# Starting an odd batch's first attention inside the even batch's trailing units

### What does this kernel compute?

```python
def _L0_attn_ref(x, ...):                      # 16 heads of 8 channels
    q, k, v = x @ Wq.T + bq, x @ Wk.T + bk, x @ Wv.T + bv
    q, k = rmsnorm(q, norm_q_w), rmsnorm(k, norm_k_w)
    attn = softmax(einsum('bqhd,bkhd->bhqk', q, k) * scale)
    out = einsum('bhqk,bkhd->bqhd', attn, v).reshape(B, S, D)
    return out @ Wo.T + bo

x = layernorm(x + _L0_attn_ref(x, ...))        # "l0"
x = layernorm(x + _L0_ffn_ref(x, ...))         # "ffn": attention whose values and outputs go through experts
x = layernorm(x + _L1_attn_ref(x, ...))        # "gla": gated linear attention
x = layernorm(x + _L1_ffn_ref(x, ...))         # "moe": 8 experts, 2 taken
```

### Which lines change?

The trunk's first 19 units (`EARLY`, the first group's maxima and their turn into rows) of an odd batch become a generator of their own, `l0(..., lead=True)`. `with_lead` steps it inside the even batch's `l0`, in the 19 units from the one on which the even batch has no scores left to make. The odd `l0` then starts at unit 19. The trunk gets four units more at its end (`TURNS`): a group's outputs are turned and normalised in units 1 and 3 of the group after it, in bank `A2`, which also holds the value products, and no longer in `A1` or `B7`. The transposed scores of the first `l0` use three banks in place of two, those of the third `l0` (beside `moe`) two in place of one. The weights in `PACE` are new. In the following diff unchanged lines are mostly left out.

```diff
 LEAD = SLOTS + 8
+TURN_AT, NORM_AT, TURNS = 1, 3, 4
+L0_UNITS = LEAD + GROUPS * SLOTS + TURNS
+EARLY = SLOTS
 RING_A = 7
...
-PER_PAIR = dict(chan_in=16, next_in=16, ve_in=16, oe_in=16, w1_in=16, w2_in=16)
+PER_PAIR = dict(chan_in=16, next_in=16, ve_in=16, oe_in=16, w1_in=16, w2_in=16, lead_link=3)
...
 PRELUDE = 6
+LEAD_FROM = 2 * PRELUDE + 4 + GROUPS * SLOTS
...
 UNIT_TIMES = dict(
-    l0=[0.3] * (2 * PRELUDE) + [5.0] * 4 + [1.04] * LEAD + [0.99] * (GROUPS * SLOTS) + [1.01] * (2 + LN_UNITS),
-    l0_odd=[1.04] * LEAD + [0.99] * (GROUPS * SLOTS) + [1.01] * (2 + LN_UNITS),
+    l0=[0.3] * (2 * PRELUDE) + [5.0] * 4 + [1.04] * LEAD + [0.99] * (GROUPS * SLOTS + TURNS) + [1.01] * (2 + LN_UNITS),
+    l0_odd=[1.04] * (LEAD - EARLY) + [0.99] * (GROUPS * SLOTS + TURNS) + [1.01] * (2 + LN_UNITS),
     ffn=[1] + [1.09] * (len(PROJ) + 1) + [0.86] * (T * EF) + [0.5] * 2 + [t for u in range(STEPS) for t in step_times(u)]
...
 PACE = {
-    ("l0_odd", "ffn"): (0.8721, [(27, 0.980), (38, 1.067), (38, 1.000), (7, 0.997)],
-        [(10, 1.000), (32, 1.148), (99, 1.000)]),
-    ("gla", "ffn"): (0.8583, [(3, 0.917), (21, 1.000), (1, 1.146), (49, 1.000)],
-        [(1, 1.254), (43, 1.000), (24, 1.305), (68, 1.000), (5, 1.081)]),
-    ("gla", "moe"): (0.9471, [(3, 1.431), (10, 1.050), (11, 1.080), (1, 0.804), (16, 0.998), (20, 0.711), (13, 1.000)],
-        [(3, 1.048), (32, 0.891), (35, 1.000), (5, 1.327)]),
-    ("l0", "moe"): (1.0019, [(12, 1.018), (4, 1.303), (27, 1.116), (38, 0.985), (38, 1.088), (7, 0.717)],
-        [(3, 0.906), (32, 2.327), (32, 1.000), (3, 0.643), (5, 1.000)]),
+    ("l0_odd", "ffn"): (0.9486, [(8, 1.676), (82, 1.000), (5, 1.001)],
+        [(1, 0.975), (9, 1.125), (16, 1.000), (16, 0.613), (2, 0.796), (92, 1.000), (5, 1.403)]),
+    ("gla", "ffn"): (1.0547, [(3, 1.000), (10, 1.667), (11, 1.105), (1, 1.600), (16, 0.928), (20, 1.000), (8, 0.685), (5, 0.898)],
+        [(1, 1.294), (9, 1.246), (16, 1.000), (16, 0.413), (2, 0.538), (24, 1.093), (22, 1.000), (22, 3.272), (24, 1.000), (5, 2.371)]),
+    ("gla", "moe"): (0.9321, [(3, 1.719), (10, 1.138), (11, 1.861), (1, 1.109), (16, 0.832), (20, 1.037), (8, 1.097), (5, 1.263)],
+        [(3, 0.717), (16, 0.905), (16, 1.149), (16, 0.936), (16, 0.737), (3, 0.448), (5, 1.809)]),
+    ("l0", "moe"): (0.9146, [(12, 0.974), (4, 1.000), (27, 0.994), (20, 1.270), (20, 1.267), (20, 0.384), (20, 1.423), (2, 1.137), (5, 1.000)],
+        [(3, 0.959), (16, 1.219), (16, 1.051), (16, 0.991), (16, 0.703), (3, 1.387), (5, 1.692)]),
 }
...
+def with_lead(even, lead):
+    for u, _ in enumerate(even):
+        if LEAD_FROM <= u < LEAD_FROM + EARLY:
+            next(lead)
+        yield
+    assert u + 1 == len(UNIT_TIMES["l0"]) and next(lead, None) is None
 def two_by_two(eng, pairs, l0, ffn, gla, moe):
-    alone("l0", l0((0, 0), first=True))
+    alone("l0", with_lead(l0((0, 0), first=True), l0((0, 1), first=True, lead=True)))
     with eng.Fori(0, pairs) as p:
...
         with eng.If(p < pairs - 1):
-            side_by_side("l0", l0((0, 2)), "moe", moe((0, 1), refill=True))
+            side_by_side("l0", with_lead(l0((0, 2)), l0((0, 3), lead=True)), "moe", moe((0, 1), refill=True))
     alone("moe", moe((pairs - 1, 1)))
...
-            def l0(batch, first=False):
+            def l0(batch, first=False, lead=False):
...
                     yield from waits(4)
-                else:
+                elif not lead:
                     load_tokens(at, par, b)
-                for u in range(GROUPS * SLOTS + LEAD):
+                for u in its_units(batch, lead):
                     g, i = divmod(u, SLOTS)
...
                     yield
+                if lead:
+                    return
                 if par == 0:
...
                 return B3 + n % 3, n - 2
+            if batch[1] == 3:
+                return A0, n
             if batch[1] == 2:
-                return (A0, B7)[n % 2], n - 1
+                return ((A0, B7)[n % 2], n - 1) if u < LEAD - 1 else (A0, n)
             return (A0 + n % 2, n - 1) if u < LEAD - 1 else (A0, n)
-        def st_bank(first, j):
-            return ((A1, B6)[j % 2], j - 1) if first else (A1, j)
-        def turn_bank(first):
-            return B7 if first else A1
+        def st_bank(batch, first, j):
+            if batch[1] == 2:
+                return (A1, B7)[j % 2], j - 1
+            return ((A1, B6, B7)[j % 3], j - 2) if first else (A1, j)
...
-            def l0(batch, first=False):
+            def l0(batch, first=False, lead=False):
                 at, par = counter(batch), batch[1] % 2
+                if lead:
+                    yield from waits(EARLY)
+                    return
                 pool.wait_ge(s["tok_in"], at("tok_in", 16))
...
-            def l0(batch, first=False):
+            def l0(batch, first=False, lead=False):
                 at, par = counter(batch), batch[1] % 2
-                class_a_free(pe, "l0", batch)
+                if not lead:
+                    class_a_free(pe, "l0", batch)
...
                     yield
-                else:
+                elif lead:
+                    pe.wait_ge(s["m_rows"], counter((batch[0], batch[1] - 1))("m_rows", GROUPS))
                     pe.wait_ge(s["stack_a"], at("stack_a", 16 * 3))
-                for u in range(LEAD + GROUPS * SLOTS):
+                for u in its_units(batch, lead):
                     g, i = divmod(u, SLOTS)
...
                         j = g * GROUP * T + min(i, GROUP * T)
-                        if i == 0:
+                        if i == 0 and g < GROUPS:
                             pe.wait_ge(m_in[g], at(f"m_in{g}", 16))
-                            if g and not first:
-                                pe.wait_ge(s["o_norm"], at("o_norm", g))
-                        if i < GROUP * T:
+                        if i < GROUP * T and g < GROUPS:
                             h, kt = GROUP * g + i % GROUP, i // GROUP
-                            to, gone = st_bank(first, j)
+                            to, gone = st_bank(batch, first, j)
                             if gone > 0:
...
                                stack[0:STACK_ROWS, 0, h, :]).then_inc(s["st_out"], 1)
-                        if i > GROUP and i % GROUP == 1:
+                        if i > GROUP and i % GROUP == 1 and g < GROUPS:
...
                             if kt == 0 and g:
-                                pe.wait_ge(s["o_sb"], at("o_sb", g))
+                                pe.wait_ge(s["o_norm"], at("o_norm", g))
                             for hh in range(GROUP):
...
                                    start=(kt == 0), stop=(kt == T - 1)).then_inc(s["pv"], 1)
-                        if i == SLOTS - 1:
-                            pe.wait_ge(s["o_sb"], at("o_sb", g + 1))
-                            if g and first:
-                                pe.wait_ge(s["o_norm"], at("o_norm", g))
-                            turn_tiles(bank[turn_bank(first)], lambda t: tiles_a[:, 4 + g % 2, t * P:(t + 1) * P]).then_inc(s["o_t"], 1)
-                    yield
+                        if i == TURN_AT and g:
+                            pe.wait_ge(s["o_sb"], at("o_sb", g))
+                            turn_tiles(bank[A2], lambda t: tiles_a[:, 4 + (g - 1) % 2, t * P:(t + 1) * P]).then_inc(s["o_t"], 1)
+                    yield
+                if lead:
+                    return
                 if first:
...
                 pe.wait_ge(s["o_norm"], at("o_norm", GROUPS))
+                if par == 0:
+                    pe.wait_ge(s["m_rows"], counter(following(batch))("m_rows", 1))
                 turn_tiles(bank[A0], lambda t: heads_out[:, t, :]).then_inc(s["at_t"], 1)
...
-            def l0(batch, first=False):
+            def l0(batch, first=False, lead=False):
                 at, par = counter(batch), batch[1] % 2
-                class_a_free(act, "l0", batch)
+                if not lead:
+                    class_a_free(act, "l0", batch)
...
                     yield from waits(4)
-                for u in range(LEAD + GROUPS * SLOTS):
+                for u in its_units(batch, lead):
                     if u >= LEAD:
...
                         j = g * GROUP * T + i
-                        if i < GROUP * T:
+                        if i < GROUP * T and g < GROUPS:
...
                                 act.wait_ge(s["pv"], at("pv", j - RING_A + 1))
-                            act.activation(probs_a[:, j % RING_A, :], bank[st_bank(first, j)[0]][:], ACT.Exp).then_inc(s["st_exp"], 1)
-                        if i == GROUP * T + 1:
+                            act.activation(probs_a[:, j % RING_A, :], bank[st_bank(batch, first, j)[0]][:], ACT.Exp).then_inc(s["st_exp"], 1)
+                        if i == GROUP * T + 1 and g < GROUPS:
...
                     yield
+                if lead:
+                    return
                 if first:
...
-            def l0(batch, first=False):
+            def l0(batch, first=False, lead=False):
```

(16 more changed lines are left out.)

### What does the profiler show before the change?

The page is one execution under the profiler, slowest core; times in us unless marked ns, Lnnn a source line. Parts: engine busy times, 40 slices in busy tenths (PEclk is TensorE's granted clock), DMA queues, the critical chain, the costliest instruction groups (busy, mean ns, idle before and its releaser), DMA issues.

```text
span 1252.4 us, 17158 instructions
## 1 busy us (share of the span) xinstructions
PE 1103.7 (88%) x4696; PEld 536.9 (43%) x4696; DVE 744.2 (59%) x1759; ACT 517.5 (41%) x1069; POOL 29.5 (2%) x31
## 2 busy tenths in 40 slices
PE   3886999998989989977879869999979999899797
PEld 1122434543356644643323333354433665456442
DVE  4863966535687656756754258664439866476512
ACT  3264246552324415224356531656440443242243
POOL 2000000000000000000000000000001000000000
PEclk8698999998999999997999979999999999899898
DMA  3514000000010010004200140000000100100000
GB/s 108 173 61 159 2 2 3 2 2 0 1 68 2 2 68 1 1 18 117 79 21 1 50 160 2 2 1 2 2 1 16 53 1 1 68 1 1 11 1 9
DMA packets 18818, 39.73 MB, mean 32 GB/s; under 512 B 3430, under 2 KB 15462, under 8 KB 17110
## 3 DMA queue, kind: packets, MB, share of 16 engines
q1 hardware_dynamic: 18716, 38.51, 9.8%
HBM read 30.91 MB, written 7.59 MB: 31 GB/s over the span
## 4 chain that ended last, share of the span: by engine, by line
PE 75%; DVE 10%; issue 6%; ACT 5%; DMA 3%; DVEq 0%; SPq 0%; ACTq 0%
PE bank L583 69%; DVE m_tok L1305 3%; PE bank L770 3%; PE bank L588 3%; ACT probs_a L993 2%; DMA experts<-w_in 1%; DVE vals L1385 1%; DMA k_scr<-probs_a 1%; DVE x_tok L1238 1%; DMA region<-k_scr 1%; DVE tiles_b L1431 1%; ACT tiles_a L997 0%; ACT f_q L1029 0%; DVE tiles_b L1643 0%; ACT tiles_b L1161 0%
## 5 line engine op out<-in xcount | busy, mean ns | idle before, releaser
L583 PE MATMUL bank<-region 128*128 128x128 f32 (+3 forms) x1120 | 258.6, 337 | 49.1 <-ACT probs_a L993 14.7
L1305 DVE TENSOR_REDUCE m_tok<-bank 128x1 f32<-128x512 f32 x256 | 168.9, 684 | 92.2 <-PE bank L583 91.5
L583 PEld LDWEIGHTS bank<-region 128*128 128x128 f32 (+2 forms) x1120 | 124.2, 149 | 228.8 <-DVE m_tok L1305 72.4
L993 ACT ACTIVATE probs_a<-bank 128x512 f32<-128x512 f32 x256 | 149.7, 596 | 171.4 <-PE bank L583 170.7
L1154 ACT ACTIVATE probs_b<-bank,b1c 128x512 f32<-128x512 f32 x128 | 88.0, 688 | 144.6 <-PE bank L583 144.6
L1431 DVE TENSOR_TENSOR tiles_b<-bank,tiles_b 128x512 f32<-128x512 f32 x128 | 88.3, 690 | 94.1 <-PE bank L583 93.5
L583 PE MATMUL bank<-probs_b,experts 128*128 128x512 f32 x256 | 133.7, 604 | 8.8 <-DMA region<-k_scr 6.7
L583 PE MATMUL bank<-tiles_b,experts 128*128 128x512 f32 x256 | 136.4, 614 | 0.1
L583 PE MATMUL bank<-x_chan,experts 128*128 128x512 f32 x256 | 136.1, 615 | 0.0
L583 PE MATMUL bank<-experts,x_chan 128*128 128x512 f32 x256 | 123.0, 604 | 2.0 <-DVE vals L1385 1.5
L1064 ACT ACTIVATE p_ring<-p_ring,f_negmax 128x128 f32<-128x128 f32 (+3 forms) x128 | 71.5, 559 | 81.8 <-DVE f_negmax L1404 80.9
(11 more groups left out here) (214 smaller groups left out, 1131.2 us busy)
## 6 DMA issues: line engine op xcount, KB each, us to landing
experts<-w_in SPq DMA_DIRECT2D x4, 2048.0 KB, 8.0
experts<-ve_in SPq DMA_DIRECT2D x2, 2048.0 KB, 7.7
experts<-oe_in SPq DMA_DIRECT2D x2, 2048.0 KB, 12.4
region<-q_scr SPq DMA_DIRECT2D x4, 864.0 KB
region<-k_scr SPq DMA_DIRECT2D x4, 864.0 KB
k_scr<-probs_a SPq DMA_DIRECT2D x6, 384.0 KB, 4.2
k_scr<-p_ring SPq DMA_DIRECT2D x6, 384.0 KB, 12.6
region<-q_scr SPq DMA_DIRECT2D x4, 288.0 KB
```

The source lines that it names most:

```text
L583: return pe.matmul(o, lhsT=l, rhs=r, start=start, stop=stop, skip_group_check=True)
L993: act.activation(probs_a[:, j % RING_A, :], bank[st_bank(first, j)[0]][:], ACT.Exp).then_inc(s["st_exp"], 1)
L1305: dve.tensor_reduce(m_tok[:, n:n + 1], bank[s_bank(batch, first, u, n)[0]][:], AX.X, ALU.max).then_inc(s["s_max"], 1)
```

### How fast was the old version?

| | |
|---|---|
| time, median of 3 | 1257.35 us (1256.41 to 1259.36) |
| the profiled execution's own time | 1254.14 us |
| its span | 1252.4 us |
| PE busy | 1103.7 us (88%) |
| DVE busy | 744.2 us (59%) |
| ACT busy | 517.5 us (41%) |
| chain of work that ended last | PE 75%, DVE 10%, issue 6%, ACT 5%, DMA 3% |
| row maxima on DVE (L1305) | 256, 168.9 us, 684 ns each |
| exponentials on ACT (L993) | 256, 149.7 us, 596 ns each |

### Faster or slower?

New time over old: 0.9936, so faster.

The changed kernel took 1247.72 us (median of 12 runs, 1244.92 to 1254.95), against 1256.42 us (12 runs, 1254.06 to 1262.56) for the kernel before beside it. The ratio is 0.9936, 95% interval 0.9913 to 0.9958: 0.64% faster, 8.0 us by the ratio. The profiled execution took 1245.5 us, its span is 1243.7 us.

A forecast was written before the change was run, and what follows sets the result against it. The prediction took PE to bound the odd attention beside ffn, with DVE close behind. Its terms, -12.6 + 1.5 + 4.5 - 3, sum to about -10 us, giving 1247 us, with a range of 1237 to 1257 us.

The forecast's parts named there:

- the four terms of the sum: Over the whole kernel: -12.6 odd attentions, +1.5 first attention, +4.5 beside moe, -3 banks and turning; about -10 us.
- the credit for the banks: All attentions: a second transposed-score bank and turned outputs not holding their bank remove short PE/ACT alternations; -3 us.
- The odd stages: -12.6 us forecast: Odd attention beside ffn: 16 score matmuls at 0.39 us leave each PE-bound stage, 6.3 us each, 12.6 us for two.
- The first attention: +1.5 us forecast: First attention, running alone: about 6 us of PE are free over some 23 us for moved work; 1.5 us charged.
- Beside moe: +4.5 us forecast: Trailing units beside moe: PE busy 18.5 of 20 us, so little is free; 4.5 of the 6.3 us charged.
- The rival: a transfer still under way when the odd attention starts: Before each odd attention: late stack transfer also holds up ffn some 6 us per pair; part of 1264 us; slower: 0.12.

### Why the prediction came out as it did

**Outcome.** The forecast was 1247 us and the measured time 1247.72 us, ratio 0.9936. Two of the four terms of the sum came out close in the stages they named, but the mechanism behind the largest holds only under some merge lists, the sum had no term for the new lists, and the credit for the banks was not found. That the total fits to 1 us is in part luck.

**The main cause** is that the two odd stages shrank by 11.7 us, from 386.9 to 375.2, after the odd batch's first 19 units had left them, under merge lists weighted anew for it; the trailing part beside moe gave 4.1 us of that back. It takes all the parts: with only the added banks for the transposed scores taken away (one in place of two beside moe, two in place of three in the first attention; "fewer score banks" below) the kernel was slower than before (1265.86 us, ratio 1.0046), and so it was with only the move undone (1266.58 us, 1.0052), or with the weights of before (1269.17 us, 1.0083). Six kernels that all turn the outputs in the new way and have the added banks, as ratios to the kernel before:

| | weights of before, the four added units weigh nothing | weights of before, the added units weighted | new lists |
|---|---|---|---|
| 19 units in the odd stage | 1.0001 [0.9972, 1.0029] | 1.0137 [1.0094, 1.0179] | 1.0052 [1.0024, 1.0079] |
| 19 units in the even trailing part | 1.0083 [1.0052, 1.0115] | 1.0060 [1.0035, 1.0085] | 0.9936 [0.9913, 0.9958] |

The move costs 0.8% in the first column and brings 0.8% in the second and 1.2% in the third. No column is the move alone: the merge goes by shares of a stage's total, so what is left of the odd attention is spread anew over ffn when 19 of its units leave. Its unit 27 comes behind 31 units of ffn before and behind 11 in the lower left kernel, behind 46 in the upper right and behind 17 in the changed one (worked out from the kernels' own merge function). The upper right kernel also runs lists made for the moved work, so the 1.2% is an upper reading; against the best kernel without the move the gain is 0.65%. Whether lists weighted anew for the kernel without the move would gain as much was not tried, and stays open.

**The odd stages: -12.6 us forecast, -11.7 measured (-4.2 and -7.5).** The prediction took 16 score matmuls at 0.39 us out of each stage, at whose head PE was 97% busy (94% over the whole stage), and let the stage shrink by that. In the two stages together PE's busy time fell from 364.1 to 350.3 us, by 13.8, and its idle time rose from 22.8 to 24.9. That is the mechanism as forecast, and a second trace of the same order, of the kernel with fewer score banks, has 376.5 us. What the prediction took for granted, and what failed, is that the rest closes up whatever the order. With the same work moved and the weights of before, the two stages took 390.1 us, against 386.3 without the move and 375.2 in the changed kernel: PE was busy for 359.1 us and idle for 31.0. The instructions are those of the changed kernel in another order, so the work that left was paid back as 6.1 us more idle time and 8.8 us more busy time than there. In the three columns of the table the two stages together changed by +3.8, -18.1 and -27.6 us with the move, and in none by the 12.6 us of the sum. A matmul's record lengthens at the lower granted clock: two matmuls of 512 columns in f32 were recorded as 1.91 us where the granted clock was 0.50, in the kernel with fewer score banks, and as 1.02 us where it was 1.00, in the changed kernel. How much of the 8.8 us is the clock and how much overlap lost between neighbours wasn't separated, nor which waits the new list removes.

**The first attention: +1.5 us forecast, -0.3 measured.** That PE's and DVE's idle time would take up the moved work is what the trace shows at 80 to 100 us: PE busy 14.8 us before and 16.9 after, DVE 7.4 and 16.1. Over all kernels of this study the stage took 116.6 to 120.2 us without the moved work (four traces) and 117.3 to 124.8 with it (five), so a cost of a few us can't be excluded.

**Beside moe: +4.5 us forecast, +4.1 measured, by compensation.** PE's busy time rose by only 2.6 us there and its idle time by 1.5, which is no more than the longer gap at the loop's edge (7.2 to 8.9). But the moved work costs more than 4.1: under the old lists it added 6.8 us (168.0 to 174.8), under the new ones 11.2 us (159.6 to 170.8), and with the old turning and a single bank 9.2 us. New list and second bank give the difference back: 166.7 us before, 159.6 us with both and without the moved work. With a single bank there for the transposed scores (and two in the first attention) the changed kernel's stage took 183.0 us and the whole kernel 1265.86 us. All these are single traces of a stage.

**Banks and turning: -3 us forecast, no gain of their own found.** The prediction credited them with shorter alternations between PE and ACT over all attentions. Alone, in the order of before, they gave a ratio of 1.0001, an interval of 3.6 us to either side, odd stages of 193.4 and 192.9 us against 194.2 and 192.7, and a stage beside moe of 168.0 us against 166.7. A gain of 3 us lies just inside the interval, but no stage shows it. Their worth is another one: with the move and the new lists, the changed kernel loses 12.2 us beside moe without the second bank. The total fit all the same since the other stages gave 0.8 us net, in place of this credit, and the first attention came out 1.8 us better.

**The rival: a transfer still under way when the odd attention starts.** The odd attention now needs at once the `stack` rows of its other twelve heads. The prediction named a late transfer of them as part of the way to 1264 us and charged nothing, since the new list seemed to put the stack ahead of the large `experts` loads. It does: its last part is issued at 707.9 us, the experts' first at 714.5. PE's gap before the second pair grew all the same, from 7.2 to 8.9 us. Over all kernels it was 5.4 us without the move and with the stack ahead, 7.2 to 7.7 without the move and with the stack behind (three kernels), 8.8 and 8.9 with the move and the stack ahead, 11.3 to 13.5 with the move and the stack behind (three kernels). So the move adds 3 to 6 us to the gap, and a stack issued behind the experts adds 2 to 5 us, 2 of them even where nothing needs it at once; a wait for its landing is not shown, and the trace puts these gaps down to no releaser ("issue"). The move under the weights of before took 1269.17 us, slower than the 1264 us of this rival, but mostly for another reason: 2.4 us of that kernel's loss against the changed one stand in this gap, and 14.9 us in the odd stages.

The Trainium skill, "DMA: Bandwidth & Descriptors", section "Queues, rings and completion order", says that each DMA engine takes descriptors in ring order. The traces agree: the output store, issued behind both the experts and the stack, landed after 14.4 us before, and after 5.4 us in the changed kernel, where the stack had gone first. First the kernel before, then the changed one (KB, us to landing):

```profile
out_dram<-x_tok SPq DMA_DIRECT2D x1, 256.0 KB, 14.4
```

```profile
out_dram<-x_tok SPq DMA_DIRECT2D x1, 256.0 KB, 5.4
```

**Other stages.** With the new lists gla beside moe took 1.8 and 2.0 us less, and gla beside ffn 0.7 and 1.2 us more; the last moe, whose order doesn't depend on the lists, took 1.1 us more. None was in the sum, and each is a difference of two single traces; an odd stage varied by 6 us with identical code.

### What carries over to other kernels?

In a kernel whose engines run one static merge of two stages, moving work changes which units are neighbours, and this can be worth more than the work itself: here the same move was a loss of 0.8% under one set of merge weights and a gain of 0.8% and 1.2% under two others. Where the merge goes by shares of a stage's total, taking units out also shifts all that are left. Price moved instructions by busy time only as what can be had, and test the move and the merge weights together and apart, the kernel without the move under re-made weights too, with added bookkeeping units given no weight so that they displace nothing. Work moved into another stage's idle time also needs its own buffers there, and its transfer ahead of the large ones: look at the order of issue in the queue as well as at the engines.

### What did the runs show of the hardware?

**The granted clock moves identical code by several us.** The start and the first attention of the changed kernel hold the same instructions in the same order whatever the lists. With the new lists they took 117.3 us, and 124.8 us in the kernel with the move and the weights of before (the added units weighted). The windows up to the first matmul of the odd stage, first of the changed kernel:

```profile
0.00:117.30 117.30, 80.50 (x342) 25.61 (x343) 74.85 (x154) 49.89 (x89) 8.32 (x13) 0.83 0.44 134
80.00:110.00 30.00, 23.20 (x131) 7.27 (x130) 16.73 (x36) 16.77 (x31) 0.00 (x0) 0.97 0.51 178
```

then of that other kernel:

```profile
0.00:124.80 124.80, 87.77 (x343) 27.14 (x344) 75.22 (x154) 50.34 (x89) 8.95 (x13) 0.76 0.42 126
80.00:110.00 30.00, 26.42 (x112) 5.98 (x110) 17.91 (x37) 16.16 (x30) 0.00 (x0) 0.77 0.36 142
```

PE's idle time is the same, 36.8 and 37.0 us, and its busy time 7.3 us longer at a mean clock of 0.76 in place of 0.83. Between 80 and 110 us it was granted 0.77 of full speed in place of 0.97, behind 20 us in which both kept PE busy (17.7 and 18.3 us at a granted clock of 1.00). The odd stages show it as well: the same instructions in the same order took 185.2 us twice at a mean clock of 0.98, 190.0 us at 0.96 and 191.3 us at 0.94. The same holds over whole runs: 22 runs of the kernel before on one chip went from 1254.91 us at a mean clock of 0.950 to 1265.69 us at 0.938 at the other end. The Trainium skill, "TensorE: Matmul & The Clock Gate", section "A second HAM failure mode: psum-queue depth-cycling", describes a clock that swings between its two levels when PE idles briefly between groups of matmuls as it cycles through banks. The kernel with a single bank for the transposed scores beside moe agrees in part: its clock was 0.74 in 680 to 710 us, against 0.94 with two banks, and between 682 and 690 us its PE idled three times, for 0.36, 0.36 and 0.79 us. Which of the waits lowers the clock isn't shown. For the first attention, where nothing in the code differed, no cause could be shown.

**A gap at the loop's edge.** All engines stop for some us where the loop jumps back, and the profile names no releaser: on PE 7.2 us before, 8.9 after, and 5.4 us in the kernel with the move undone under the new lists. No run isolated it.
